# Key-summed context attention of layer 3: the sum taken over the raw context and projected afterwards, the four batches in one stream, and the key softmax scaled on GpSimd

### Which function is being tuned?

```python
q = softmax(heads(x @ Wq.T + bq), axis=-1)      # over the 16 features of a head
k = softmax(heads(y @ Wk.T + bk), axis=-1)
v = heads(y @ Wv.T + bv)
k_cumsum = sum(k, axis=-2, keepdims=True)       # over the 4096 context tokens
D_inv = 1.0 / sum(q * k_cumsum, axis=-1, keepdims=True)
kv = einsum('bhnd,bhne->bhde', k, v)
out = q + einsum('bhnd,bhde->bhne', q, kv) * D_inv
return out @ Wp.T + bp
```

### What does the change do?

Let `A = softmax(y Wk + bk)`. Where the kernel before added up `A^T (y Wv)`, the new one adds up `A^T [y, 1]`, a 256 x 257 sum, and forms `(A^T y) Wv` once for each batch: the sum is copied to SBUF (`m`), turned by four transposes (`mT`) and projected. The value bias enters as before, times the keys' sum. The context is therefore loaded in two layouts, features on partitions (`ctxT`) and tokens on partitions (`ctx`, four buffers of 512 KB).

The blocks of the four batches are one block. The copy, the turn, the projection, the product with the queries and the division of a batch are issued 3 to 8 pairs into the next batch's stream; two pairs of PSUM banks alternate for the sums. Four PSUM banks hold key projections, where two banks held keys and two held values. The scaling of the exponentials by the inverse sum moves from VectorE to GpSimd. ScalarE no longer copies values.

```diff
         ctx = sb([P, 2, CT, KC])
-        ek, kk = sb([P, 4, 2, C]), sb([P, 3, 2, C])
-        ksmall = sb([P, 3, 2, 2, H])
-        v = sb([P, 4, 2, CT, P + 1])
+        ek, kk = sb([P, 4, 2, C]), sb([P, 4, 2, C])
+        ksmall = sb([P, 3, 4, 2, H])
+        y = sb([P, 4, CH, C + 1])
+        m, mT = sb([P, CT, C + 1]), sb([P, CT, C])
         kv, ks = sb([P, CT, P]), sb([P, CT, P])
-        ksum = sb([P, CT])
...
+        PAIRS, CHUNKS, LAG = S // (2 * P), S // KC, 3
+        TURN_AT, PROJECT_AT, APPLY_AT = LAG + 1, LAG + 3, LAG + 5
+        batch_at = lambda j, offset: (j - offset) // PAIRS - 1 if j - offset >= PAIRS and (j - offset) % PAIRS == 0 else None
...
+            low_bank = lambda b: 4 + 2 * (b % 2)
+
+            @block.sync
+            def _(sp):
+                for g in range(B * CHUNKS):
+                    b, ch = g // CHUNKS, g % CHUNKS
+                    if g >= 2:
+                        sp.wait_ge(product_ready, 2 * (g - 1))
+                    sp.dma_start(ctx[:, g % 2, :, :],
+                                 d["ctxT"][b, :, ch * KC:(ch + 1) * KC].rearrange("(k p) n -> p k n", p=P)
+                                 ).then_inc(ctx_in[g % 2], 16)
+                    if g >= 4:
+                        sp.wait_ge(kv_done, 2 * (g - 3))
+                    sp.dma_start(y[:, g % 4, :, 0:C],
+                                 d["ctx"][b, ch * KC:(ch + 1) * KC, :].rearrange("(t p) c -> p t c", p=P)
+                                 ).then_inc(y_in[g % 4], 16)
+
+            @block.tensor
+            def _(pe):
+                def project(j):
+                    g = j // 2
+                    if j % 2 == 0:
+                        pe.wait_ge(ctx_in[g % 2], 16 * (g // 2 + 1))
+                    if j >= 4:
+                        pe.wait_ge(k_biased, j - 3)
+                    for t in range(2):
+                        for k in range(CT):
+                            column = (2 * (j % 2) + t) * P
+                            mm = nc.tensor.matmul(ps[:, j % 4, t * C:(t + 1) * C], ctx[:, g % 2, k, column:column + P],
+                                                  wkv[:, k, 0:C], start=k == 0, stop=k == CT - 1)
+                    mm.then_inc(product_ready, 1)
+
+                def sums(j):
+                    g, b = j // 2, j // PAIRS
+                    if j == 0:
+                        pe.wait_ge(ones_done, 1)
+                    if j % 2 == 0:
+                        pe.wait_ge(y_in[g % 4], 16 * (g // 4 + 1))
+                    if j % PAIRS == 0 and b >= 2:
+                        pe.wait_ge(res_done, CT * (b - 1))
+                    pe.wait_ge(k_ready, j + 1)
+                    for t in range(2):
+                        for f in range(CT):
+                            mm = nc.tensor.matmul(ps[:, low_bank(b) + f, 0:C + 1], kk[:, j % 4, t, f * P:(f + 1) * P],
+                                                  y[:, g % 4, 2 * (j % 2) + t, :], start=j % PAIRS == 0 and t == 0,
+                                                  stop=j % PAIRS == PAIRS - 1 and t == 1)
+                    mm.then_inc(kv_done, 1)
+
+                def turn(b):
+                    pe.wait_ge(m_copied, CT * (b + 1))
+                    for k in range(CT):
+                        for f in range(CT):
+                            mm = nc.tensor.transpose(ps[:, low_bank(b), k * C + f * P:k * C + (f + 1) * P],
+                                                     m[:, f, k * P:(k + 1) * P], core.ident[:, :])
+                    mm.then_inc(m_turned, 1)
+
+                def values(b):
+                    pe.wait_ge(mT_copied, b + 1)
+                    for f in range(CT):
+                        for k in range(CT):
+                            mm = nc.tensor.matmul(ps[:, low_bank(b) + 1, f * P:(f + 1) * P], mT[:, k, f * P:(f + 1) * P],
+                                                  wkv[:, k, C + f * P:C + (f + 1) * P], start=k == 0, stop=k == CT - 1)
+                    mm.then_inc(projected, 1)
+
+                def apply(b):
+                    pe.wait_ge(made, CT * (b + 1))
+                    for f in range(CT):
+                        queries = qT[:, f, b * T:(b + 1) * T]
+                        nc.tensor.matmul(ps[:, low_bank(b) + f, 0:T], kv[:, f, :], queries, start=True, stop=True)
+                        nc.tensor.matmul(ps[:, low_bank(b) + f, T:2 * T], ks[:, f, :], queries, start=True,
+                                         stop=True).then_inc(applied, 1)
+
+                for j in range(B * PAIRS + APPLY_AT + 1):
+                    if j < B * PAIRS:
+                        project(j)
+                    if 0 <= j - LAG < B * PAIRS:
+                        sums(j - LAG)
+                    if batch_at(j, TURN_AT) is not None:
+                        turn(batch_at(j, TURN_AT))
+                    if batch_at(j, PROJECT_AT) is not None:
+                        values(batch_at(j, PROJECT_AT))
+                    if batch_at(j, APPLY_AT) is not None:
+                        apply(batch_at(j, APPLY_AT))
+
+            @block.vector
+            def _(dve):
+                steps = [0]
+
+                def after(instruction):
+                    steps[0] += 1
+                    instruction.then_inc(step, 1)
+                    dve.wait_ge(step, steps[0])
+
+                def biased(j):
+                    dve.wait_ge(product_ready, j + 1)
+                    if j >= 4:
+                        dve.wait_ge(k_ready, j - 3)
+                    nc.vector.tensor_tensor(ek[:, j % 4], ps[:, j % 4, :].rearrange("p (t c) -> p t c", t=2),
+                                            bkv[:, 0:C].unsqueeze(1).to_broadcast([P, 2, C]),
+                                            ALU.add).then_inc(k_biased, 1)
+                    dve.wait_ge(k_biased, j + 1)
+                    nc.vector.tensor_reduce(flat(ksmall[:, 0, j % 4]), h2(ek[:, j % 4]), AX.X,
+                                            ALU.max).then_inc(max_done, 1)
+
+                def invert(j):
+                    dve.wait_ge(exp_done, j + 1)
+                    nc.vector.tensor_reduce(flat(ksmall[:, 1, j % 4]), h2(ek[:, j % 4]), AX.X,
+                                            ALU.add).then_inc(sum_done, 1)
+                    dve.wait_ge(sum_done, j + 1)
+                    nc.vector.reciprocal(flat(ksmall[:, 2, j % 4]), flat(ksmall[:, 1, j % 4])).then_inc(inverted, 1)
+
+                def copy_sums(b):
+                    dve.wait_ge(kv_done, PAIRS * (b + 1))
+                    if b >= 1:
+                        dve.wait_ge(made, CT * b)
+                        dve.wait_ge(m_turned, b)
+                    for f in range(CT):
+                        nc.vector.tensor_copy(m[:, f, :], ps[:, low_bank(b) + f, 0:C + 1]).then_inc(m_copied, 1)
+
+                def make(b):
+                    dve.wait_ge(projected, b + 1)
+                    dve.wait_ge(m_copied, CT * (b + 1))
+                    if b >= 1:
+                        dve.wait_ge(applied, CT * b)
+                    for f in range(CT):
+                        after(nc.vector.scalar_tensor_tensor(out=kv[:, f, :], in0=bkv[:, C + f * P:C + (f + 1) * P],
+                                                             scalar=m[:, f, C:C + 1],
+                                                             in1=ps[:, low_bank(b) + 1, f * P:(f + 1) * P],
+                                                             op0=ALU.mult, op1=ALU.add))
+                        nc.vector.tensor_scalar(ks[:, f, :], core.block16[:, :], m[:, f, C:C + 1], None, ALU.mult)
+                        nc.vector.tensor_tensor(kv[:, f, :], kv[:, f, :], core.block16[:, :],
+                                                ALU.mult).then_inc(made, 1)
+
+                def result(b):
+                    for f in range(CT):
+                        dve.wait_ge(applied, CT * b + f + 1)
+                        after(nc.vector.reciprocal(rden[:, f, :], ps[:, low_bank(b) + f, T:2 * T]))
+                        after(nc.vector.tensor_tensor(rden[:, f, :], ps[:, low_bank(b) + f, 0:T], rden[:, f, :],
+                                                      ALU.mult))
+                        nc.vector.tensor_tensor(res[:, f, b * T:(b + 1) * T], rden[:, f, :], qT[:, f, b * T:(b + 1) * T],
+                                                ALU.add).then_inc(res_done, 1)
+
+                for j in range(B * PAIRS + APPLY_AT + 1):
+                    if j < B * PAIRS:
+                        biased(j)
+                    if 1 <= j <= B * PAIRS:
+                        invert(j - 1)
+                    if batch_at(j, LAG) is not None:
+                        copy_sums(batch_at(j, LAG))
+                    if batch_at(j, PROJECT_AT) is not None:
+                        make(batch_at(j, PROJECT_AT))
+                    if batch_at(j, APPLY_AT) is not None:
+                        result(batch_at(j, APPLY_AT))
+
             @block.gpsimd
             def _(pool):
```

(76 more changed lines are left out.)

### What did one profiled run look like?

How to read it: one execution, slowest core, us unless ns; L and a number is a source line. 1 busy time by engine, 2 the same in 40 slices (tenths; PEclk the granted TensorE clock), 3 DMA queues, 4 the chain that set the end, 5 groups by cost and what they waited for, 6 DMA issues and landing times. The chain is left out here.

```text
span 7117.9 us, 99535 instructions
## 1 busy us (share of the span) xinstructions
PE 5946.2 (84%) x34724; PEld 3275.5 (46%) x34724; DVE 4053.9 (57%) x8559; ACT 3123.6 (44%) x7764; POOL 1074.3 (15%) x1138
## 2 busy tenths in 40 slices
PE   5799898969588579999888987888877998887877
PEld 3344443423355334444345553333334655556754
DVE  5566576739511356767662334988976445525631
ACT  3455565510133135545442115988986224532211
POOL 4333231004432410101000002111100000001100
PEclk8899999979799889999998998999987769998998
DMA  3323232130488532323111114232311000031100
GB/s 115 96 77 101 79 98 60 50 110 1 157 258 258 161 95 78 90 78 87 50 35 36 36 38 136 82 96 87 87 56 48 1 1 7 1 110 50 49 16 25
DMA packets 284005, 550.46 MB, mean 77 GB/s; under 512 B 31998, under 2 KB 189572, under 8 KB 264692
## 3 DMA queue, kind: packets, MB, share of 16 engines
q1 hardware_dynamic: 265172, 494.00, 23.5%
q0 software_dynamic: 18336, 50.09, 1.9%
HBM read 415.25 MB, written 128.75 MB: 76 GB/s over the span
## 5 line engine op out<-in xcount | busy, mean ns | idle before, releaser
L2740 DVE TENSOR_REDUCE t<-banks 128x1 f32<-128x512 f32 x2048 | 1348.5, 688 | 364.5 <-PE banks L2619 297.6
L2848 ACT ACTIVATE t<-banks 128x1024 f32<-128x1024 f32 x1024 | 1049.0, 1025 | 712.2 <-PE banks L2647 555.9
L3079 ACT ACTIVATE t<-banks,t 128x256 f32<-128x256 f32 x2048 | 938.2, 513 | 77.6 <-DVE t L3016 55.2
L2619 PE MATMUL banks<-t 96*128 96x512 bf16 x2048 | 793.2, 396 | 139.7 <-PEq L67 81.6
L3016 DVE TENSOR_REDUCE t<-banks 128x4 f32<-128x1024 f32 x512 | 623.5, 1219 | 98.4 <-PE banks L2962 58.3
L2660 PE MATMUL banks<-t 128*17 128x256 f32 x8192 | 644.0, 386 | 15.6 <-ACT t L2816 13.5
L2647 PE MATMUL banks<-t 97*128 97x256 bf16 x4096 | 622.1, 274 | 0.0
L3079 ACT ACTIVATION_READ_ACCUMULATOR t<-banks,t 128x1 f32 x2048 | 494.3, 246 | 0.0
L2647 PEld LDWEIGHTS banks<-t 97*128 97x128 bf16 x4096 | 389.0, 99 | 224.7 <-issue 81.7
L2619 PEld LDWEIGHTS banks<-t 96*128 96x128 bf16 x2048 | 197.5, 97 | 628.5 <-DVE t L2740 419.8
L2975 PE MATMUL banks<-t 128*17 128x256 f32 x4096 | 331.2, 410 | 158.8 <-DVE t L3027 106.9
(11 more groups left out here) (433 smaller groups left out, 9466.4 us busy)
## 6 DMA issues: line engine op xcount, KB each, us to landing
t<-in_L_ffn_w SPq DMA_DIRECT2D x127, 640.0 KB, 5.7
t<-scratch_k SPq DMA_DIRECT2D x192, 384.0 KB
t<-scratch_k SPq DMA_DIRECT2D x192, 256.0 KB
scratch_k<-t SPq DMA_DIRECT2D x128, 384.0 KB, 15.5
xn_feat<-in_ctxT SPq DMA_DIRECT2D x80, 512.0 KB, 15.8
t<-in_ctxT SPq DMA_DIRECT2D x48, 512.0 KB
scratch_k<-t SPq DMA_DIRECT2D x192, 128.0 KB, 2.4
t<-scratch_k SPq DMA_DIRECT2D x192, 128.0 KB
```

Of the source, the lines that this page charges most:

```text
L2619: mm = nc.tensor.matmul(ps[:, 4 + g % 2, :], qstack[0:SHIFT, h, t * P:(t + 1) * P], kstack[0:SHIFT, slot(h), kc * KC:(kc + 1) * KC], start ...
L2740: nc.vector.tensor_reduce(gm[:, h % 2, g // NK, g % NK:g % NK + 1], ps[:, 4 + g % 2, :], AX.X, ALU.max).then_inc(max_done, 1)
L2848: nc.scalar.activation(p[:, i % 3, :].rearrange("p (b t) -> p b t", b=2), ps[:, 2 * (i % 2):2 * (i % 2) + 2, :], ACT.Exp).then_inc(exp_don ...
L3079: nc.scalar.activation(p[:, i % SL, j * T:(j + 1) * T], ps[:, 2 * (i % 3) + j // 2, (j % 2) * T:(j % 2 + 1) * T], ACT.Exp, bias=nm[:, i % ...
```

### How long did it take before?

| what | us |
|---|---|
| median of 3 timed runs (lowest, highest) | 7122.54 (7117.57, 7132.04) |
| span of the profiled execution | 7117.9 |
| first context load of this layer issued | 6454.0 |
| first projection of keys and values starts | 6457.9 |
| last projection of keys and values starts | 6793.0 |
| last VectorE operation of the fourth finish starts | 6808.58 |

### Faster or slower?

The edit saved 1.5% of the run time.

| | before | after |
|---|---|---|
| median of 4 timed runs, us | 7123.34 | 7012.88 |
| lowest to highest, us | 7117.57 to 7132.04 | 7011.47 to 7017.25 |
| ratio, 95% interval | | 0.9847 (0.9833 to 0.9861) |
| span of the profiled execution, us | 7117.9 | 7012.2 |
| the layer's context part, first load issued to end of the last division, us | 355.0 | 250.1 |

The medians lie 110 us apart, the two profiled executions 105.7 us; the timed runs of before alone spread over 15 us. The context part accounts for 104.9 of the 105.7 us. Another 0.6 us come just ahead of it (its first load is issued at 6453.39 instead of 6453.97 us; the block with only the memset is gone), and the rest of the program takes the same time in both.

What follows compares the result with a forecast made beforehand. TensorE was taken to set the pace at about 3.45 us per pair; first load, pairs, slow start, extra work, stalls and last drain summed to 266 us against 355, saving 89, shaded to 86: 7036 us, range 7018 to 7060.

Steps and rivals of the forecast that it cites:

- TensorE sets the pace, and a pair costs 3.45 us afterwards: Inside a batch: 8 instructions of 256 columns and 8 of 257 per pair, about 3.45 us, TensorE busy throughout.
- both engines would fit under the pace: Per pair: VectorE falls to about 2.4 us, GpSimd has two operations of 1.06 us, both under 3.45 us.
- Loads do not bind at twice the bytes: Context loads: twice the bytes in less time raise the DMA share from 0.15 to about 0.4, without binding.
- the first load: Start of the layer's context part: the first load adds 4 us to the sum.
- The sum: Whole context part: 4 + 221 + 3 + 10 + 6 + 22 = 266 us, against 355.
- 64 pairs: Main stream of the layer: 64 pairs take 221 us instead of 276.
- the last drain and finish: End of the layer: last drain and finish, with turn and projection in a row, 22 us.
- The stalls of 2 us per batch: Batch finishes: 8 us of VectorE work stalls the stream about 2 us each time, 6 us in the sum.
- TensorE's extra work: Batch finishes: turn, values and queries take TensorE some 3.5 us a batch, 10 us in the sum.
- the slow start: Slow start of the stream: 3 us in the sum.
- The shading: Whole kernel: the summed saving of 89 us was lowered to 86 us.
- The way to the other side: GpSimd and VectorE obstruct each other: 5.0 us per pair, layer 365 us, kernel 7132 us; chance of slower 0.03.

### Why the prediction missed, point by point

**Outcome and main cause.** The kernel became 110 us faster by the medians (7123.3 to 7012.9 us), and 105 us against 7 further runs of the kernel before (7118.0 us), where 86 were forecast, with 7018 us as the lower edge of the range. In the traces the layer's context part went from 355.0 to 250.1 us. Two things did it, and each was measured by undoing it alone in the changed kernel. TensorE has less to multiply: a pair of tiles takes 3.46 instead of 4.35 us, 64 times, 56.6 us; with the old multiplications put into the new stream the pace went back to the old 8.69 us for two pairs and the part took 311.9 us. (That kernel leaves out half of the columns of most sums, as the kernel before had only 129 in each, and 3.4 us of its time go to the first pair of each batch, which has both the old products and the wide sums.) And three of the four drains, finishes and first loads are hidden: with each batch in a block of its own again the part took 298.6 us, 48.6 us more. The sum, 56.6 + 48.6 = 105.2 us, agrees with the whole gain of 104.9 us. Taken straight from the times of the part the split is the same to within 2 us: 58.4 us for the multiplications in the one stream, and 355.0 - 308.5 = 46.5 us for the stream with the old multiplications. The second share holds a gain in clock too: the mean granted clock of the part was 0.91 before, 0.98 after, and 0.93 with each batch in a block of its own.

**TensorE sets the pace, and a pair costs 3.45 us afterwards.** Right: 3.46 us measured, TensorE busy 52.00 of 52 us at the full clock (granted clock 1.00). The other engines could not have set it: with the scaling put back on VectorE alone, VectorE was busy 26.3 of 30 us and the pace stayed at 3.46 us. That move to GpSimd therefore gave nothing; the forecast had only said that both engines would fit under the pace.

**Loads do not bind at twice the bytes.** Right: the DMA share came to 0.45 (0.4 forecast), and only the first load was waited for, 3.8 us after its issue.

**The sum.** This is where it failed. The forecast put the part at 266 us, and it took 250.1:

- *The pairs and the last drain overlapped in the sum.* 64 pairs were put at 221 us and the last drain and finish at 22 us. The 221 us hold all 64 sums. The forecast does not say where its 22 us begin, but they fit only a count from the end of the last projection: from there the kernel before took 15.7 us to the end of its last division, and turn and projection came on top. The last four sums come after that point, so they were counted twice: 4 x 1.73 = 6.9 us. This is the largest error. Measured, the last projection ended 226.1 us after the first one began, extra work and slow start included, and the tail after it was 20.15 us.
- *The stalls of 2 us per batch did not come,* 6 us too much. The forecast named 8 us of VectorE work in a finish and took from it a stall, without asking when the keys are wanted. VectorE does fall behind in a finish (the next bias 2.6 us late, the keys of the pair before it 4.3 us late). But keys are ready 7.0 us after their product while the sum starts 10.2 us after it, which is 3.2 us of room, and TensorE's own 1.7 us of query products lie between: 3.2 + 1.7 - 4.3 = 0.6 us, and 0.58 us were measured between keys and sum at the first seam. With the sums two pairs behind instead of three the room was gone: stalls of 2.1 to 3.6 us appeared at each seam.
- Smaller terms: the tail took 20.15 instead of 22 us, TensorE's extra work 9.2 instead of 10, the slow start about 2.3 instead of 3, the first load 3.8 instead of 4, and the pairs 221.55 instead of 221. All together 6.9 + 6 + 1.85 + 0.8 + 0.7 + 0.2 - 0.55 = 15.9 us.

**The shading.** The sum gave 89 us and was shaded to 86, away from the outcome. The range then ended at 7018 us; the gain of the profiled executions (105.7 us), taken off the 7122.5 us of before, would also have lain just below it, at 7016.8.

**The way to the other side.** The forecast's rival was that GpSimd and VectorE get in each other's way, so that a pair takes 5.0 us. It did not come: the 128 GpSimd operations took 1.06 us each, exactly as before with half as many, and VectorE's operations of the stream kept 0.68 to 0.69 us. A rule that bears on this is in the Trainium skill, "SBUF — State Buffer", section "Who interferes with whom": a VectorE instruction with at most one SBUF input and outside the modes that use two ports does not contend with GpSimd. This trace agrees, since the stream's bias reads one operand from PSUM and its reductions have one input.

### What carries over to other kernels?

When sections of a forecast are added up, draw each with a start and an end on one time line; here a drain counted from the last projection and a full count of pairs shared 6.9 us. In a software pipeline with a lag, ask when the consumer needs a value and when it is there, and let every piece of work that is inserted move both; 3.2 us of room plus 1.7 us of inserted TensorE work hid the 4.3 us by which a finish on VectorE made the keys late. Where TensorE has no gap and the others keep up, moving work among the others gave nothing here (the part was even 0.5 us shorter with the scaling back on VectorE), while summing first and projecting once, which the algebra allows, gave the full share of the multiplications.

### What did the runs show of the hardware that was not expected?

**A VectorE instruction blocked by GpSimd, after all.** In the kernel after, at a seam (timeline of GpSimd and VectorE):

```profile
6535.34 1.06 POOL L708 TENSOR_TENSOR t<-t 128x512 f32<-128x512 f32 x1
...
6535.84 0.64 DVE L670 TENSOR_SCALAR t<-block,t 128x128 f32<-128x128 f32 x1
6536.40 0.28 DVE L671 TENSOR_TENSOR t<-t,block 128x128 f32<-128x128 f32 x1
...
6536.97 0.28 DVE L670 TENSOR_SCALAR t<-block,t 128x128 f32<-128x128 f32 x1
```

The same tensor-scalar instruction takes 0.64 us when it meets a running GpSimd operation and 0.28 us when it doesn't; of eight the longest took 642 ns and the median 287. The next VectorE instruction starts at 6536.40, when the GpSimd operation ends. With TensorE's old multiplications put into the new stream, one of them starts 0.08 us behind a GpSimd operation and takes nearly as long as it (timeline):

```profile
6709.95 1.06 POOL L713 TENSOR_TENSOR t<-t 128x512 f32<-128x512 f32 x1
...
6710.03 1.06 DVE L675 TENSOR_SCALAR t<-block,t 128x128 f32<-128x128 f32 x1
```

In both cases it ends 0.08 us after the GpSimd operation. With the scaling back on VectorE, where GpSimd is idle at that point, all eight took 286 to 288 ns. The Trainium skill, "SBUF — State Buffer", section "Who interferes with whom", names tensor-scalar among the instructions that can take the shared port pair, and says the later one blocks fully; the 0.36 us here agree. It cost nothing, as VectorE had room.

**A wait costs more than its row shows.** With the sums two pairs behind, a group of multiplications waited 0.28 us by its row, but the spacing grew by 2.17 - 1.73 = 0.44 us. In the steady stream neighbouring groups overlap in the trace by 0.16 us (1.89 us long, 1.73 us apart), and a wait uses up that overlap before it shows. So a stall is better read from the spacing of the groups than from their idle time. The load of the stationary operand, which otherwise starts about 0.2 us ahead of its multiplication, started only 0.03 us ahead here (6518.16 and 6518.19 us); what that adds was not measured by itself.
